# Second-piece expert weights: a ScalarE copy inside SBUF in place of DMA loads from the inputs

## What was changed

The three DMA loads for each second piece and their semaphores are gone. ScalarE waits once for the tables of experts and for all resident weights, reads six experts into registers in the step of block 8, and copies the weights of one second piece from `w_gu_flat` (512 columns) and `w_down_flat` (256 columns) into the same `spare_w` buffers: one copy in each of two of every three steps, from block 9 on. The sets of blocks 38 and 39 are copied in the steps of blocks 35 and 36. TensorE waits for two copies where it waited for three loads. Also, pieces with no tail to blank now write their 64 blank rows each to a place of its own behind `sorted_rows`, which grows for it, where all wrote to row 0; this adds two chained VectorE operations on one column to the sort.

```diff
--- before.py
+++ after.py
@@ -45,7 +45,7 @@
 PARTS = [0, E + 8, E + 16, BLOCKS]
 BLOCKS_PER_LOAD = 8
 SPARES = 6
-SPARES_FROM = 12
+SPARES_FROM, SPARES_EACH, SPARES_AHEAD = 9, 3, 3
 RING = 24
 TAILS_FROM = 8
 AWAKE_BEFORE_LAST, AWAKE_AFTER_LAST = 2, 11
@@ -115,7 +115,7 @@
 
 LAYER_NORMS = in_order(lambda b: [(1, b - 1), (0, b + 2)])
 
-SORT_STEPS = 3 + (E.bit_length() - 1) + 17
+SORT_STEPS = 3 + (E.bit_length() - 1) + 19
 EXPERT_STEPS = 4
 
 
@@ -144,7 +144,7 @@
             return ctx.enter_context(nc.semaphore(name))
 
         bank = [ctx.enter_context(nc.psum_tensor(f"bank{n}", [P, 512], F32)) for n in range(8)]
-        sorted_rows = nc.dram_tensor("sorted_rows", ((E + 1) * CAP, ROW), F32).ap()
+        sorted_rows = nc.dram_tensor("sorted_rows", ((E + 1) * CAP + P * PIECE, ROW), F32).ap()
 
 
         w_gu = sb("w_gu", [P, E, 2 * F])
@@ -250,6 +250,7 @@
         level = sb("level", [P, 1])
         one_col = sb("one_col", [P, 1])
         first_level = sb("first_level", [P, 1])
+        spare_row = sb("spare_row", [P, 1])
 
 
         sh_tanh = sb("sh_tanh", [P, 2, T // 2])
@@ -343,7 +344,7 @@
         scattered = sem("scattered")
         rows_in_s = [sem(f"rows_in_s{n}") for n in range(RING)]
         c_mul = sem("c_mul")
-        spare_in = [sem(f"spare_in{n}") for n in range(SPARES)]
+        spare_made = sem("spare_made")
         c_tfull = sem("c_tfull")
         c_tout = sem("c_tout")
         c_gfull = sem("c_gfull")
@@ -413,7 +414,7 @@
         def row_starts(engine, rows, b, n):
 
             _, starts = nc.values_load_multi_w_load_instructions(
-                rows[0:1, b:b + n], engines=[engine], min_val=0, max_val=(E + 1) * CAP - P,
+                rows[0:1, b:b + n], engines=[engine], min_val=0, max_val=(E + 1) * CAP + (P - 1) * PIECE,
                 skip_runtime_bounds_check_because="DVE makes them from counts of at most TOKENS rows in E experts")
             return starts
 
@@ -495,31 +496,10 @@
 
                 sp.wait_ge(tails_kept, 16 * pieces_in(end))
                 for k in range(first, end):
-                    if k >= E + SPARES:
-                        load_spare(k, k + 1)
                     room_for(At(k))
                     for m, row in enumerate(row_starts(mybir.EngineType.SP, first_row, pieces_in(k), PIECES)):
                         sp.dma_start(rows_in[m * PIECE:(m + 1) * PIECE, k % RING], sorted_rows[bass.ds(row, PIECE), :]
                                      ).then_inc(rows_in_s[k % RING], 16)
-
-            def load_spare(first, end):
-
-                _, experts = nc.values_load_multi_w_load_instructions(
-                    expert_row[0:1, pieces_in(first) + 1:pieces_in(end):PIECES], engines=[mybir.EngineType.SP],
-                    min_val=0, max_val=(E - 1) * FC * D,
-                    skip_runtime_bounds_check_because="DVE counts at most E experts and takes the minimum with E - 1")
-                for k, expert in zip(range(first, end), experts):
-                    o = overflow(At(k))
-                    if o >= SPARES:
-                        sp.wait_ge(c_dfull, k - SPARES + 1)
-                    spare, landed_in = spare_w[:, o % SPARES], spare_in[o % SPARES]
-                    for n, w in enumerate((rg_w, ru_w)):
-                        of = w.rearrange("e p (h n) -> (e p h) n", h=FC)[bass.ds(expert, FC * D)]
-                        sp.dma_start(spare[:, n * F:(n + 1) * F].rearrange("p (h n) -> p h n", h=FC),
-                                     of.rearrange("(p h) n -> p h n", h=FC)).then_inc(landed_in, 16)
-                    of = rd_w.rearrange("e f n -> (e f) n")[bass.ds(expert, FC * D)]
-                    sp.dma_start(spare[:, 2 * F:].rearrange("p (c n) -> p c n", c=FC),
-                                 of.rearrange("(c p) n -> p c n", p=P)).then_inc(landed_in, 16)
 
             for e in range(E):
                 load_first(e)
@@ -528,9 +508,6 @@
                 if TAILS_FROM - 1 <= e < TAILS_FROM - 1 + PARTS[1] - E:
                     k = E + e - (TAILS_FROM - 1)
                     blank_tails(pieces_in(k), pieces_in(k + 1))
-                if e >= SPARES_FROM and (e - SPARES_FROM) % 3 == 0 and (e - SPARES_FROM) // 3 < SPARES:
-                    k = E + (e - SPARES_FROM) // 3
-                    load_spare(k, k + 1)
             load_overflow(E, PARTS[1])
 
             def landed(end):
@@ -930,7 +907,7 @@
                     last.then_inc(c_gfull, 1)
                 else:
 
-                    pe.wait_ge(spare_in[overflow(b) % SPARES], 48 * (overflow(b) // SPARES + 1))
+                    pe.wait_ge(spare_made, 2 * (overflow(b) + 1))
                     for part_of in range(2):
                         for rows, w in pieces_of(b, part_of * F, F):
                             last = nc.tensor.matmul(to[rows, part_of * F:(part_of + 1) * F], rows_t[:, b.k % 2, rows], w,
@@ -1122,7 +1099,57 @@
             batches(step, other_gates)
 
 
+            at = {}
+
+            def second_experts(first, end):
+
+                if first == 0:
+                    act.wait_ge(expert_done, EXPERT_STEPS)
+                    act.wait_ge(s_routed_w, 16 * 2 * E // 8)
+                    for landed in s_down_w:
+                        act.wait_ge(landed, 16)
+                _, experts = nc.values_load_multi_w_load_instructions(
+                    expert_row[0:1, PIECES * first + 1:PIECES * end:PIECES], engines=[mybir.EngineType.Activation],
+                    min_val=0, max_val=(E - 1) * FC * D,
+                    skip_runtime_bounds_check_because="DVE counts at most E experts and takes the minimum with E - 1")
+                at.update(zip(range(first, end), experts))
+
+            def copy_up(o):
+
+                if o >= SPARES:
+                    act.wait_ge(c_dfull, E + o - SPARES + 1)
+                nc.scalar.copy(spare_w[:, o % SPARES, 0:2 * F], w_gu_flat[:, bass.ds(at[o] * (2 * F // (FC * D)), 2 * F)]
+                               ).then_inc(spare_made, 1)
+
+            def copy_down(o):
+
+                nc.scalar.copy(spare_w[:, o % SPARES, 2 * F:], w_down_flat[:, bass.ds(at[o], FC * D)]).then_inc(spare_made, 1)
+
+            def copies(b):
+
+
+                if b.k < E:
+                    turn, rest = divmod(b.k - SPARES_FROM, SPARES_EACH)
+                    if b.k == SPARES_FROM - 1:
+                        second_experts(0, SPARES)
+                    elif 0 <= turn < SPARES and rest == 0:
+                        copy_up(turn)
+                    elif 0 <= turn < SPARES and rest == 1:
+                        copy_down(turn)
+                    return
+                copies_for(overflow(b) + SPARES_AHEAD)
+
+            def copies_for(o):
+
+                if SPARES <= o < overflow(At(part[1])):
+                    second_experts(o, o + 1)
+                    copy_up(o)
+                    copy_down(o)
+
             def block_step(b):
+                if part[0] > 0 and b.k == part[0] - 1:
+                    for n in range(SPARES_AHEAD):
+                        copies_for(overflow(b) + 1 + n)
                 n = b + 1
                 if in_part(n):
                     act.wait_ge(c_tfull, n.count(1, 1))
@@ -1134,6 +1161,7 @@
                     if b.k >= 2:
                         act.wait_ge(c_act, b.count(1, -1))
                     nc.scalar.activation(r_silu[:, b.k % 2], RU[b.k % 3][:, 0:F], ACT.Silu).then_inc(c_silu_done, 1)
+                    copies(b)
                 o = b + -1
                 if in_part(o) and o.k >= E:
                     act.wait_ge(c_afull, overflow(o) + 1)
@@ -1415,7 +1443,10 @@
                 chained(V.tensor_scalar(open_col[:, :], left_col[:, :], 0.0, None, ALU.is_gt))
                 chained(V.scalar_tensor_tensor(out=open_col[:, :], in0=left_col[:, :], scalar=float(PIECE), in1=open_col[:, :],
                                                op0=ALU.is_lt, op1=ALU.mult))
-                chained(V.tensor_tensor(tail_col[:, :], tail_col[:, :], open_col[:, :], ALU.mult))
+                chained(V.tensor_scalar(spare_row[:, :], row_number, float(PIECE), float((E + 1) * CAP), ALU.mult, ALU.add))
+                chained(V.scalar_tensor_tensor(out=tail_col[:, :], in0=tail_col[:, :], scalar=spare_row[:, :],
+                                               in1=open_col[:, :], op0=ALU.subtract, op1=ALU.mult))
+                chained(V.tensor_tensor(tail_col[:, :], tail_col[:, :], spare_row[:, :], ALU.add))
                 assert steps[0] == SORT_STEPS
 
             def tables_out():
```

## What the kernel has to compute

```python
logits = x @ gate_w                                  # 4096 tokens, E = 32 experts
topk_ids = jnp.argmax(logits, axis=-1)
scores = jax.nn.sigmoid(jnp.max(logits, axis=-1))[:, None]
xs = x * scores
tokens_per_expert = jnp.zeros((E,), jnp.int32).at[topk_ids].add(1)
order = jnp.argsort(topk_ids)
sorted_x = xs[order]
g = ragged_dot(sorted_x, routed_gate_w, tokens_per_expert)    # weights [32, 128, 256]
u = ragged_dot(sorted_x, routed_up_w, tokens_per_expert)
d = ragged_dot(silu(g) * u, routed_down_w, tokens_per_expert) # weights [32, 256, 128]
out = shared_out + d[jnp.argsort(order)]
```

## The kernel as it stood

| | |
|---|---|
| time before, median of 3 runs | 275.83 us (275.1 to 276.0) |
| the profiled execution's own time | 274.73 us |
| its span in the profile | 272.9 us |
| mean granted TensorE clock | 0.971 |
| busy in the span: TensorE matmuls, VectorE, ScalarE, GpSimd | 238.4, 185.4, 104.2, 117.3 us |

### One profiled run, no edit

How to read it: one execution, slowest core, us unless ns; L and a number is a source line. 1 busy time by engine, 2 the same in 40 slices (tenths; PEclk the granted TensorE clock), 3 DMA queues, 4 the chain that set the end, 5 groups by cost and what they waited for, 6 DMA issues and landing times.

```text
span 272.9 us, 5200 instructions
## 1 busy us (share of the span) xinstructions
PE 238.4 (87%) x1548; PEld 187.0 (69%) x1548; DVE 185.4 (68%) x651; ACT 104.2 (38%) x291; POOL 117.3 (43%) x139
## 2 busy tenths in 40 slices
PE   1689999999999999999999969998985799999550
PEld 1435686869779688697787857546984699876330
DVE  2643679899999999999888897652652255654240
ACT  2025545454472463543727243004431244334220
POOL 1331436341323735734445077250552456575340
PEclk9995999999999999999999999999998899999996
DMA  6999999999000110111129034238666899533400
GB/s 160 302 342 356 319 313 348 345 289 299 1 2 1 59 60 8 67 44 59 60 91 311 23 116 147 89 116 259 173 183 197 259 309 323 150 92 107 115 15 7
DMA packets 35740, 44.47 MB, mean 163 GB/s; under 512 B 4269, under 2 KB 30905, under 8 KB 35705
## 3 DMA queue, kind: packets, MB, share of 16 engines
q1 hardware_dynamic: 32376, 35.64, 43.9%
q0 software_dynamic: 3328, 8.41, 8.5%
HBM read 29.13 MB, written 17.01 MB: 169 GB/s over the span
## 4 chain that ended last, share of the span: by engine, by line
PE 54%; DVE 12%; SPq 11%; DMA 9%; issue 7%; ACT 2%; POOL 2%; POOLq 0%; DVEq 0%
PE bank L699 11%; PE bank L788 7%; PE bank L742 6%; PE bank L720 5%; DMA out<-tok 4%; PE bank L800 4%; SPq L492 4%; PE bank L729 3%; SPq L486 3%; PE bank L706 3%; DMA tok<-sorted_rows 2%; PE bank L928 2%; SPq L415 2%; PE bank L664 2%; PE bank L936 2%
## 5 line engine op out<-in xcount | busy, mean ns | idle before, releaser
L637 POOL DMA_INDIRECT out<-tok x40 | 39.4, 984 | 45.3 <-DVE tok L1457 37.6
L1446 DVE TENSOR_TENSOR tok<-tok,bank 128x256 f32<-128x256 f32 x40 | 16.8, 420 | 35.0 <-ACT tok L1136 21.1
L591 POOL TENSOR_TENSOR arena<-arena 128x512 f32<-128x512 f32 x16 | 20.3, 1268 | 46.4 <-issue 36.8
L604 POOL DMA_INDIRECT sorted_rows<-tok,pos_all x32 | 32.0, 1001 | 12.5 <-issue 7.6
L699 PE MATMUL bank<-arena,w_qk 128*128 128x512 f32 x64 | 34.7, 650 | 1.3 <-ACT arena L1009 0.9
L928 PE MATMUL bank<-tok,w_gu 128*128 128x128 f32 x256 | 34.9, 280 | 0.0
L788 PE MATMUL bank<-ht,w_sgu 128*128 128x256 f32 x128 | 33.0, 383 | 1.7 <-DVE sh_act_t L1315 1.0
L928 PEld LDWEIGHTS bank<-tok,w_gu 128*128 128x128 f32 x256 | 32.0, 196 | 0.2
L742 PEld LDWEIGHTS bank<-arena 128*128 128x128 f32 x160 | 21.3, 191 | 7.2 <-issue 6.5
L1239 DVE TENSOR_TENSOR arena<-bank,tab 128x512 f32<-128x512 f32 x32 | 21.7, 678 | 6.3 <-PE bank L699 6.2
L1136 ACT ACTIVATE tok<-bank 128x256 f32<-128x256 f32 x40 | 15.4, 384 | 25.7 <-PE bank L928 19.1
(11 more groups left out here) (142 smaller groups left out, 461.9 us busy)
## 6 DMA issues: line engine op xcount, KB each, us to landing
sorted_rows<-w_gu SPq DMA_DIRECT2D x1, 6352.5 KB, 24.4
tok<-sorted_rows SPq DMA_DIRECT2D x32, 192.5 KB, 4.0
w_gu<-in_L_ffn_routed_gate_w SPq DMA_DIRECT2D x4, 1024.0 KB, 13.0
w_gu<-in_L_ffn_routed_up_w SPq DMA_DIRECT2D x4, 1024.0 KB, 12.0
tok<-in_L_attn_x SPq DMA_DIRECT2D x8, 256.0 KB, 5.1
sorted_rows<-sorted_rows SPq DMA_DIRECT2D x16, 96.2 KB
tok<-sorted_rows SPq DMA_DIRECT2D x16, 96.2 KB, 2.5
arena<-in_L_ffn_routed_gate_w SPq DMA_DIRECT2D x8, 128.0 KB, 2.6
```

What stands on the lines that cost most here:

```text
L591: nc.gpsimd.tensor_tensor(qkt[:, b.k % 2, m], rope_parts[:, 2 * m], rope_parts[:, 2 * m + 1], ALU.add).then_inc(rot_done, 1)
L604: nc.gpsimd.indirect_dma_start(out=sorted_rows, out_offset=bass.IndirectOffsetOnAxis(ap=pos_all[:, b.k, j:j + 1], axis=0), in_=tok[:, b.k, ...
L637: nc.gpsimd.indirect_dma_start(out=out_rows, out_offset=bass.IndirectOffsetOnAxis(ap=rows_in[:, o.k % RING, C_NUM:C_NUM + 1].bitcast(I32), ...
L1446: V.tensor_tensor(dest, r_silu[:, b.k % 2], RU[b.k % 3][:, F:2 * F], ALU.mult).then_inc(c_act, 1)
```

## Timing with the edit

Run time went down by 2.8%.

The changed kernel took 268.22 us (median; 267.42 to 269.07) against 275.91 us for the kernel before on the same chip: a ratio of 0.9717, 95% interval 0.9663 to 0.9771, so 7.7 us or 2.8% faster. Its profiled execution took 267.59 us with a span of 265.8 us, 7.1 us less than the 272.9 us of before.

The account below looks back on a forecast made before the run. TensorE was taken as paced by late rows, through SyncE's queue and full DMA engines. Gains of 4, 4 and 3 us sum to 11; less copies (0.5 to 1) and tails (0.3), about 10 net: 266.0 us, likely 262.5 to 269.5.

Parts of the forecast that it names:

- the hold on SyncE's queue: Routed stage: one set of spare loads holds SyncE's queue, the chain, for about 1.9 us, so rows come late.
- Early part: Up to block 16: two sets of spare loads leave the queue, so TensorE starts block 16 about 4 us earlier.
- a little for rows that land sooner: Load at 212.73 us: besides going out 3.7 us earlier, it lands a little sooner; before, landing took 3.80 us.
- The blank tails still set the pace there: First routed blocks: blank tails still hold the queue, so some waiting near 205 to 211 us stays.
- Middle part: Block 16 to block 32: 26 us shrink to 22, 16 blocks at 1.37 us each, a gain of 4 us.
- The row that was taken as a sign of late rows: Routed stage: DMA engines, filled by eight sets of 3.1 MB, at share 1.00 and 319 GB/s, slow row loads.
- Late part: Final blocks: the last two sets hold the queue and cost about 3 us of waiting, which goes too.
- Price of the copies: ScalarE: 0.38 us for 256 columns, some 0.6 for 512; most hide, the last two sets may cost 0.5 to 1 us.
- Bytes: Routed stage: eight sets of spare loads, 3.1 MB, fill the DMA engines and make rows late; the change removes this.
- the forecast 0.3 us loss: Sort: two more chained VectorE steps may delay the tails by 0.3 us.
- The way to the other side: ScalarE's copies and dynamic reads hold back every step, over 0.3 us a block on 40 blocks: 277 us; slower 0.04.

## Review

### Why the prediction was nearly right: the queue, and a middle term that was too large

The change took the weight loads of second pieces off SyncE's queue and gave them to ScalarE as copies inside SBUF; 266.0 us were forecast, with a range of 262.5 to 269.5, and 268.22 us measured. The direction held, and so did the mechanism of the early and the late part; that of the middle part did not. The forecast gain was 10 us and the measured one 7.7.

**The main cause of the gain is the hold on SyncE's queue.** With all the copies kept and 24 one-row DMAs of 512 bytes put back at the old places of the queue, the kernel took 277.36 us where each issue held the queue for about 0.54 us, and 271.75 us where it held it for 0.22 to 0.31; the real loads held it for 0.34 to 0.45. So between 3.5 us and the whole of the gain is lost again with almost no bytes. The middle of the two, 274.6 us, would put 6.3 of the 7.7 us on the queue alone; that split is an interpolation, and the slower of the two kernels also had a granted clock of 0.50 in 210 to 215 us of its profiled execution, where the kernel before had 0.71.

**Early part, forecast 4 us, measured 3.4.** Between the first transpose of rows and that of block 16 the time fell from 30.44 to 27.01 us. The forecast had the queue 3.7 us earlier, two sets at 1.87 us each, and a little for rows that land sooner. The rows did land sooner: those that block 16 waited for took 3.80 us before, and in the changed kernel block 15's, the last that TensorE waited for, took 2.64. How the 3.4 us divide between the two is open, as block 16 no longer waits for rows at all. One issue of a blank tail held the queue for 1.40 us in this execution in place of about 0.54, which accounts for part of what is missing. The blank tails still set the pace there, as forecast: from block 11 to 15 the transposes came every 2.5 us and not every 1.45. The low clock of the kernel before in 210 to 215 us, 0.71, which followed a wait of 3.18 us, was not part of the early gain, as block 16 waited 1.85 us more for its rows behind it.

**Middle part, forecast 4 us, measured 1.1: this is the step that failed.** The forecast set the 26 us from block 16 to 32 against 22 us, 16 blocks at 1.37 us each where rows are there, a pace that none of its rows shows. The changed kernel ran 17 steps in 24.64 us, which is 1.45 us a step: up products 0.89, down products 0.45, and 0.11 of the transpose that nothing hides. The stretch of 26.1 us that was quoted also held 17 steps, from block 15's products at 216.90 to block 32's at 243.00. So only 1.4 us of waiting was there to be had, and it was not for rows: the slow steps of that stretch, 1.79 and 2.18 us, came while an output scatter of 5.73 us stood on the chain. The row that was taken as a sign of late rows, a DMA share of 1.00 at 319 GB/s in 220 to 225 us, showed TensorE busy for 5.00 of 5.00 us in the same line; the row load of 3.80 us that was put beside it was in flight earlier, from 212.73 us. With the six early sets back on SyncE's queue and only the last two copied, this stretch took 24.70 us although the DMA share was 0.96 and 0.97 in 220 to 230 us, and in the kernel before with only its blank tails changed, all loads kept, it took 24.70 too. So even the 1.1 us may be one execution's late output scatter and not the change.

**Late part, forecast 3 us, measured 3.1.** The cause is a wait inside an in-order queue. SyncE stood until 248.44 us for the buffer of block 32, and the rows of blocks 38 and 39 were behind that wait. With only these two sets given back to SyncE the stretch from block 33 to 39 took 15.17 us again, and with only these two taken from it 12.18 us; before it was 15.20, and after 12.08. With the one-row DMAs into SBUF at the old places it was 14.74 us, so the wait costs without the bytes too. The two halves gained 1.4% and 1.6%, and the whole 2.8%.

**Price of the copies, forecast 0.6 and 0.38 us each and 0.5 to 1 us in all for the last sets, measured 0.61 and 0.40 us each and nothing that is seen in the total.** The Trainium skill's page "ScalarE: Activation LUTs" (What ACT_TABLE_LOAD costs) gives an ACTIVATE with immediate scale and bias 186 ns and 0.833 ns for each element of a partition; an estimate by that page for copies of this size is 612 and 399 ns, and the trace agrees with 610 and 397. In the middle TensorE kept its 1.45 us a step with the copies between, and of the two steps that hold the last two sets of copies one took 2.02 us (from block 37's transpose at 246.50 to 38's at 248.52 us) in place of 1.93, and the other 1.93; with only these two sets copied, the first took 2.21. ScalarE had nothing but the next row copy to do while TensorE ran its up products, and the copies lay in that time: a row copy behind one began at 215.72 us, 0.54 us after its transpose in place of 0.31, and the products that need it at 216.74.

**Bytes.** The loads issued from ScalarE's queue at the places of the copies, with SyncE's queue as short as in the changed kernel, took 271.53 us, 3.3 us more than the copies (2.1 us between the profiled spans). Three output scatters stood on the chain for 5.1 to 5.9 us each and the middle took 26.69 us. The Trainium skill's page "DMA: Bandwidth & Descriptors" (Issuing engines are not separate DMA queues) says that issuing from several engines saves only the time of the issuing; the trace agrees: the early stretch was 27.65 us, nearly as short as the changed kernel's, while the bytes still cost. So the queue and the bytes are not two terms that add: 6.3 and 3.3 us are more than 7.7. A reading that fits, and that no run separates, is that SyncE, held back by its queue, sent rows slowly enough for the bytes to pass (24.70 us for the middle at a share of 0.96 to 0.97), and freed, it sends 17 row loads in some 9 us and meets them (26.69 us at a share of 1.05 to 1.10). The copy removes both.

**The second part of the change,** rows of their own for tails that aren't needed, with two more VectorE steps, took 275.78 us alone against 275.49: the forecast 0.3 us loss isn't visible, and no gain either.

**The way to the other side** that the forecast named, copies so dear that they hold back every step, did not show: TensorE's waits in the stage name none of them.

### What to carry to other kernels

Count a stretch's floor from the step of the engine that bounds it (here 1.45 us, read as the distance between two starts and not as a sum of durations) times the number of steps, before you price a saving there; a full DMA share is no wait if the same line shows TensorE busy all the time. In a queue that issues in order, a wait for a buffer holds everything behind it, also loads that have room: give such loads to another engine, or put them behind. Data that is already in SBUF can be moved there by an engine with idle time, which takes both the issue and the bytes away; another queue takes away only the first.

### What the hardware showed that was not expected

- The time that a DMA issue holds SyncE's queue did not follow its bytes: one row of 512 bytes into SBUF 0.22 to 0.31 us, 128 KB into SBUF 0.34 to 0.45 (one of 24 took 0.75), and one row of 512 bytes from device memory to device memory 0.50 to 0.55. An experiment that stands in small DMAs for large ones has to be read with its own issue times.
- TensorE's clock fell in the middle of the stage in some kernels and not in others. Before block 13 it waited 3.18 us (kernel before), 3.34, 3.65 and 2.75 us, and the granted clock of 210 to 215 us was then 0.71, 0.50, 0.50 and 0.66; in the other four, whose longest waits for rows in that stretch were 0.9 (the changed kernel), 1.05, 1.8 and 1.86 us, it stayed at 1.00. Full speed is 2.4 GHz and 0.50 the lower level, 1.2 GHz. At 0.71 one group of up products took 1.92 us in place of 0.89. Late in the run with only the last two sets on SyncE, two waits of 1.09 and 1.86 us within 6 us came ahead of a clock of 0.69 and 1.6 us more at the end. But the kernel before had waits of 1.00 and 1.90 us at the same blocks and kept 1.00, so the waits alone do not tell when the clock falls; what decides it is open.
- With the same code ahead of it the routed stage began up to 2.2 us apart between executions, which is more than several of the differences here; only distances within the stage were compared.
